# The last tile of a graph network's last step, made in two column halves

## The chip, the cores and the metric

The kernel runs on the 8 cores of one Trainium2 chip, each on its own batches, without traffic between them. Its time is the device time of the slowest core, in microseconds (us); a time is the median of several executions. A profile is one more execution, recorded by the hardware profiler on all cores, and the rows shown are those of the slowest one.

## The reference

The input `x` holds 32 batches of 256 nodes with 256 features, `adj` is a 256 x 256 matrix. A layer norm and a relu give h; three steps of a gated graph network follow, and the result is added to x:

```python
h = jnp.maximum(_layernorm(x, axis=-1), 0.0)
for _ in range(3):
    a_in = einsum('nm,bmd->bnd', adj, h); a_out = a_in
    av = concatenate([a_in, a_out], axis=-1)
    z = sigmoid(lin(av, w3_w, w3_b) + lin(h, u3_w, u3_b))
    r = sigmoid(lin(av, w4_w, w4_b) + lin(h, u3_w, u3_b))
    hv = tanh(lin(av, w5_w, w5_b) + lin(r * h, u5_w, u5_b))
    h = (1.0 - z) * h + z * hv
return x + h
```

As a_in and a_out are equal, the kernel adds the two halves of each weight w3, w4, w5 once.

## The kernel before, in words

Each core has four batches, in two groups of two. Each step of a group is a segment, six in all, and the two groups take turns. A group has 512 rows, and a row 256 features. In segments 0 to 4 the state lies turned, features on the partitions, 512 rows in the free dimension (KC = 2 chunks of 128 features). The last segment (`LAST`) makes hv the natural way round, rows on the partitions: RB = 4 tiles of 128 rows by D = 256 features, so that the results can be stored as they come.

Every matrix product is done in fp32r as three matmuls, hi by hi, hi by lo and lo by hi (`triple`, L311 to 315), each with its own weight load. A tile of hv takes two parts. The W5 part (`first_hv`, L547 to 550) multiplies the aggregated state by W5, KC = 2 triples of 256 columns, onto a bias that ScalarE copied into PSUM before (`bias_in_psum`, L698 and L700). The U5 part (L565 to 568) does the same with r * h and U5 and counts `hv_nat_done`. `ps_hv_nat(i)` says where tile i lies: tiles 0 and 1 in `ps_h`, 2 and 3 in `ps_a`.

The order on TensorE in the last segment is written out: W5 part of tile 0, the products of z, W5 parts of tiles 1 and 2, eight transposes of z into `ps_t` (L560), W5 part of tile 3, then the U5 parts of tiles 0 to 3. ScalarE makes tanh of each tile (L717). GpSimd makes `kept`, x less (z - 1) * h, four tiles one after the other (L306), from `zh_less_h`, which VectorE makes when z is turned (L944). VectorE then does z * hv of tile i (L959) and the result kept + z * hv of tile i - 1 (L954) by turns; the result of the last tile comes at the end. SP stores results 0 to 2 as they are counted in `y1_ready` (L275), ScalarE's queue the last one (L720). Waits and counts are semaphores written by hand; each engine takes its instructions in the order of the program.

Of the kernel before, what the change touches and what calls it, by code (L numbers as in the profile page):

```python
# [8 lines left out]
ALU = mybir.AluOpType  # L9
ACT = mybir.ActivationFunctionType  # L10
# [3 lines left out]
P = 128  # L14
# [3 lines left out]
SEGS = STEPS * GROUPS  # L18
# [4 lines left out]
ADJ, U3, W4, W5, W34, U5 = range(6)  # L23
# [4 lines left out]
def gnn_kernel(nc, x, adj_t, weights, bias_cols_in, bias_rows_in, out):  # L28
# [8 lines left out]


    _, _, RB, D = x.shape
    NCH = adj_t.shape[1]  # L40
    N = NCH * P
    GB = RB // NCH
    ROWS = RB * P
    KC = D // P
# [5 lines left out]
    with ExitStack() as ctx:  # L50
        def sb(name, shape, dt=F32):
            return ctx.enter_context(nc.sbuf_tensor(name, shape, dt))

        def psum(name, shape):
            return ctx.enter_context(nc.psum_tensor(name, shape, F32))

        def sem(name):
            return ctx.enter_context(nc.semaphore(name))
# [11 lines left out]
        mat_hi = sb("mat_hi", [P, 6, KC, D], F32R)  # L70
        mat_lo = sb("mat_lo", [P, 6, KC, D], F32R)
# [5 lines left out]
        bias_twice = sb("bias_twice", [P, 2, D])  # L77
# [11 lines left out]
        y_out = [sb(f"y_out{q}", [P, RB, D]) for q in range(GROUPS)]  # L89


        a_hi = sb("a_hi", [P, KC, ROWS], F32R)
        a_lo = sb("a_lo", [P, KC, ROWS], F32R)
        r = sb("r", [P, KC, ROWS])
        rh = sb("rh", [P, KC, ROWS])
        rh_hi = sb("rh_hi", [P, KC, ROWS], F32R)
        rh_lo = sb("rh_lo", [P, KC, ROWS], F32R)
# [15 lines left out]
        kept = sb("kept", [P, RB, D])  # L113
        hv_nat = sb("hv_nat", [P, RB, D])
        z_hv = sb("z_hv", [P, RB, D])


        ps_a = psum("ps_a", [P, KC, ROWS])
        ps_r = psum("ps_r", [P, KC, ROWS])
# [17 lines left out]
        bias_in_psum = sem("bias_in_psum")  # L137
# [24 lines left out]
        z_ready = sem("z_ready")  # L162
# [17 lines left out]
        kept_ready = sem("kept_ready")  # L180
        hv_nat_done = sem("hv_nat_done")
        hv_nat_ready = sem("hv_nat_ready")
        z_hv_ready = sem("z_hv_ready")
        y0_ready = sem("y0_ready")
        y1_ready = sem("y1_ready")
# [26 lines left out]
        def ps_z_nat(i):  # L212

            return ps_t[:, i // 2, (i % 2) * D:(i % 2 + 1) * D]

        def ps_hv_nat(i):


            return ps_h[:, i, 0:D] if i < 2 else ps_a[:, i % 2, D:2 * D]

        def move_source(k, w):

            return bounce[k].rearrange("(q i) w e -> w i q e", i=BK)[w]
# [11 lines left out]
        def _(sp):  # L235
# [19 lines left out]
            def move_in(s, k, parts):  # L255

                sp.wait_ge(bounced[k], 16 * (s + 1))
                for w in parts:
                    sp.dma_start(move_target(s % GROUPS, k, w), move_source(k, w)).then_inc(moved_in[k], 16)
# [50 lines left out]
        def _(pe):  # L310
            def triple(dst, st_hi, st_lo, mv_hi, mv_lo, first, last):  # L311

                pe.matmul(dst, st_hi, mv_hi, start=first, stop=False, skip_group_check=True)  # L313
                pe.matmul(dst, st_hi, mv_lo, start=False, stop=False, skip_group_check=True)  # L314
                return pe.matmul(dst, st_lo, mv_hi, start=False, stop=last, skip_group_check=True)  # L315
# [7 lines left out]
            def natural_product(i, mat, st_hi, st_lo, k, last):  # L323

                rows = slice(i * P, (i + 1) * P)
                return triple(ps_hv_nat(i), st_hi[:, k, rows], st_lo[:, k, rows],
                              mat_hi[:, mat, k, :], mat_lo[:, mat, k, :], False, last)

            def aggregate(q, c, b):

                cols = slice(c * P, (c + 1) * P)
                for m in range(NCH):
                    mm = triple(ps_a[:, c, b * N:(b + 1) * N],
                                nat_hi[q][:, b * NCH + m, cols], nat_lo[q][:, b * NCH + m, cols],
                                mat_hi[:, ADJ, m, :], mat_lo[:, ADJ, m, :], m == 0, m == NCH - 1)
                return mm
# [208 lines left out]

            def first_hv(i):

                pe.wait_ge(bias_in_psum, i // 2 + 1)
                for k in range(KC):
                    natural_product(i, W5, a_hi, a_lo, k, False)  # L550

            first_hv(0)
            z_product(LAST)
            first_hv(1)
            first_hv(2)
            for k in range(KC):

# [4 lines left out]
            first_hv(RB - 1)  # L562

            pe.wait_ge(rh_split, KC * SEGS)
            for i in range(RB):  # L565
                for k in range(KC):
                    mm = natural_product(i, U5, rh_hi, rh_lo, k, k == KC - 1)
                mm.then_inc(hv_nat_done, 1)


        @block.scalar
        def _(act):
# [76 lines left out]
            def round_natural(s, k):  # L649

                q = s % GROUPS
                act.wait_ge(moved_in[k], 16 * BP * (s + 1))
                nc.scalar.activation(chunk(nat_hi[q], k), moved_chunk(q, k), ACT.Copy).then_inc(nat_hi_ready, 1)  # L653
# [34 lines left out]
            for s in range(1, SEGS):  # L688
                round_a(s)
                if s == 1:  # L690
                    copy_turned(1, range(GB))
                if s < LAST:
                    round_state(s - 1)
                if s == LAST:

                    act.wait_ge(hv_ready, KC * LAST)
                    act.wait_ge(bias_twice_ready, 2)
                    nc.scalar.activation(ps_h[:, :, 0:D], bias_twice[:], ACT.Copy).then_inc(bias_in_psum, 1)  # L698
                    act.wait_ge(a_split, KC * SEGS)
                    nc.scalar.activation(ps_a[:, :, D:2 * D], bias_twice[:], ACT.Copy).then_inc(bias_in_psum, 1)  # L700
                make_r(s)
                round_rh(s)
                if s == LAST:

                    act.wait_ge(bounced[1], 16 * LAST)
                    for w in range(BP // 2, BP):
                        act.dma_start(move_target(0, 1, w), move_source(1, w)).then_inc(moved_in[1], 16)
                make_z(s)
                if s < LAST:

                    round_natural(s - 1, 0)
                    make_hv(s)
                    round_natural(s - 1, 1)
            for i in range(RB):

                act.wait_ge(hv_nat_done, i + 1)
                nc.scalar.activation(hv_nat[:, i], ps_hv_nat(i), ACT.Tanh).then_inc(hv_nat_ready, 1)  # L717

            act.wait_ge(y1_ready, RB)
            act.dma_start(out[1][:, RB - 1], y_out[1][:, RB - 1]).then_inc(y_stored, 16)  # L720


# [1 line left out]
        def _(dve):  # L724
# [225 lines left out]
            def make_result(i):  # L950

                dve.wait_ge(z_hv_ready, i + 1)
                dve.wait_ge(kept_ready, i + 1)
                nc.vector.tensor_tensor(y_out[1][:, i], kept[:, i], z_hv[:, i], ALU.add).then_inc(y1_ready, 1)  # L954

            for i in range(RB):

                dve.wait_ge(hv_nat_ready, i + 1)
                nc.vector.tensor_tensor(z_hv[:, i], ps_z_nat(i), hv_nat[:, i], ALU.mult).then_inc(z_hv_ready, 1)  # L959
                if i:  # L960
                    make_result(i - 1)
            make_result(RB - 1)


# [41 lines left out]
```

## Time and profile before

| what | us |
|---|---|
| median of 3 runs | 120.15 (120.05 to 120.37) |
| the profiled execution | 120.87 |
| its span, first to last instruction, slowest core (core 3) | 119.3 |
| spans of the eight cores | 117.0 to 119.3 |
| TensorE, matmuls: busy | 110.5 (93%) |
| TensorE, weight loads: busy | 93.2 (78%) |
| VectorE: busy | 81.9 (69%) |
| ScalarE: busy | 61.6 (52%) |
| GpSimd: busy | 8.4 (7%) |

The busy times are of the whole span. Matmuls and weight loads overlap, and the ends of matmuls are modelled, so steps from start to start say more than durations. In a timeline a row has the start, the time from the first start to the last end of the merged instructions, the engine, the line, what is written and read, the shape and the count; in brackets stands the idle time ahead of it and who ended it. PE is TensorE's matmuls, PEld its weight loads, DVE VectorE, ACT ScalarE, POOL GpSimd; a name with q is an engine's queue or sequencer.

### The profile page before, as it was taken

The numbers are of one execution on the slowest core, as the hardware profiler recorded it, in microseconds if no ns is written. First come the engines' busy times: TensorE is split into PE (matmuls) and PEld (weight loads), VectorE is DVE, ScalarE is ACT, GpSimd is POOL, SyncE is SP. The second block draws the span as 40 slices with busy tenths as digits, with TensorE's granted clock in tenths as the row PEclk, the third lists the DMA queues.
The fourth block names the chain that finished last, engine by engine and source line by source line (L and its number), as shares of the span: only waits on it lengthen the run. The fifth ranks groups of instructions, "written<-read, shape, count | busy, mean of one in ns | idle before, by whom it ended". The sixth has DMA issues, their size and how long they took to land.

```text
span 119.3 us, 1959 instructions; the slowest of 8 cores (117.0 to 119.3 us)
## 1 busy us (share of the span) xinstructions
PE 110.5 (93%) x577; PEld 93.2 (78%) x577; DVE 81.9 (69%) x150; ACT 61.6 (52%) x102; POOL 8.4 (7%) x16
## 2 busy tenths in 40 slices
PE   4954999999999999999999999999999999999960
PEld 3733898778988778988888978888987789888950
DVE  0465899954698836997427997148987079947682
ACT  3152485759943766256364267263564472566040
POOL 4110500230000000000000000000000000000350
PEclk9999999999999999999999999999999999999997
DMA  1899542000002440024510033500225300254404
GB/s 61 143 275 338 171 80 79 5 0 3 0 0 87 157 109 5 0 88 140 156 55 0 0 117 111 132 0 0 86 92 114 68 3 0 88 149 114 179 9 170
DMA packets 9802, 10.09 MB, mean 85 GB/s; under 512 B 1216, under 2 KB 7104, under 8 KB 9792
## 3 DMA queue, kind: packets, MB, share of 16 engines
q1 hardware_dynamic: 9216, 9.45, 26.7%
q0 software_dynamic: 144, 0.26, 1.4%
q10 hardware_dynamic: 432, 0.26, 0.8%
q8 instruction: 5, 0.08, 0.3%
q14 instruction: 5, 0.04, 0.1%
HBM read 6.30 MB, written 3.67 MB: 84 GB/s over the span
## 4 chain that ended last, share of the span: by engine, by line
PE 84%; DMA 7%; DVE 2%; issue 1%; SPq 1%; POOLq 1%; ACT 1%; DVEq 1%; POOL 0%; ACTq 0%
PE ps_r L313 12%; PE ps_r L314 12%; PE ps_r L315 12%; PE ps_h L315 7%; DMA u_nat<-dram_u 7%; PE ps_h L314 7%; PE ps_h L313 7%; PE ps_r L401 5%; PE ps_h L401 5%; PE ps_a L314 4%; PE ps_a L315 4%; PE ps_a L313 4%; PE ps_r L388 3%; PE ps_a L367 1%; PE ps_t L356 1%
## 5 line engine op out<-in xcount | busy, mean ns | idle before, releaser
L845 DVE TENSOR_TENSOR nat_lo<-moved,nat_hi 128x512 fp32r<-128x512 f32 x8 | 5.5, 692 | 15.6 <-ACT nat_hi L653 15.6
L313 PE MATMUL ps_r<-a_hi,mat_hi 128*128 128x512 f32 x40 | 15.9, 397 | 0.0
L314 PE MATMUL ps_r<-a_lo,mat_hi 128*128 128x512 f32 x40 | 15.9, 397 | 0.0
L315 PE MATMUL ps_r<-a_hi,mat_lo 128*128 128x512 f32 x40 | 15.8, 395 | 0.0
L612 ACT ACTIVATE a_hi<-ps_a 128x512 fp32r<-128x512 f32 x12 | 7.0, 603 | 12.7 <-PE ps_a L315 12.7
L634 ACT ACTIVATE z<-ps_r,bias_z 128x512 f32<-128x512 f32 x12 | 8.1, 687 | 10.1 <-PE ps_r L315 9.6
L313 PE MATMUL ps_a<-mat_hi,nat_hi 128*128 128x256 f32 x40 | 11.3, 283 | 0.0
L315 PE MATMUL ps_a<-mat_hi,nat_lo 128*128 128x256 f32 x40 | 11.3, 282 | 0.0
L314 PE MATMUL ps_a<-mat_lo,nat_hi 128*128 128x256 f32 x40 | 11.3, 281 | 0.0
L620 ACT ACTIVATE r<-ps_r,bias_r 128x512 f32<-128x512 f32 x12 | 8.1, 687 | 5.1 <-PE ps_r L315 3.8
L802 DVE TENSOR_TENSOR rh<-r,hT 128x512 f32<-128x512 f32 x12 | 8.1, 685 | 3.1 <-ACT r L620 3.0
L315 PEld LDWEIGHTS ps_r<-a_hi,mat_lo 128*128 128x128 f32 x40 | 7.5, 188 | 1.9
L313 PEld LDWEIGHTS ps_r<-a_hi,mat_hi 128*128 128x128 f32 x40 | 7.5, 188 | 1.8
L306 POOL TENSOR_TENSOR kept<-x_in,zh_less_h 128x256 f32<-128x256 f32 x4 | 2.8, 744 | 87.3 <-DVE zh_less_h L944 87.3
L626 ACT ACTIVATE rh_hi<-rh 128x512 fp32r<-128x512 f32 x12 | 7.6, 633 | 2.5 <-DVE rh L802 2.3
L314 PEld LDWEIGHTS ps_r<-a_lo,mat_hi 128*128 128x128 f32 x40 | 7.5, 188 | 1.7
L807 DVE TENSOR_TENSOR rh_lo<-rh,rh_hi 128x512 fp32r<-128x512 f32 x12 | 8.2, 690 | 0.8 <-ACT rh_hi L626 0.2
L640 ACT ACTIVATE hv<-ps_h,bias_h 128x512 f32<-128x512 f32 x10 | 6.8, 695 | 3.4 <-PE ps_h L315 3.4
L795 DVE TENSOR_TENSOR a_lo<-ps_a,a_hi 128x512 fp32r<-128x512 f32 x12 | 8.0, 676 | 0.5 <-ACT a_hi L612 0.2
L313 PE MATMUL ps_r<-hT_hi,mat_hi 128*128 128x512 f32 x20 | 8.0, 399 | 0.0
L314 PE MATMUL ps_r<-hT_lo,mat_hi 128*128 128x512 f32 x20 | 7.9, 397 | 0.0
L315 PE MATMUL ps_r<-hT_hi,mat_lo 128*128 128x512 f32 x20 | 7.9, 395 | 0.0
(132 smaller groups left out, 254.0 us busy)
## 6 DMA issues: line engine op xcount, KB each, us to landing
bounce<-blocks SPq DMA_DIRECT2D x10, 256.0 KB, 2.0
moved<-bounce SPq DMA_DIRECT2D x38, 64.0 KB, 2.2
w_nat<-dram_w SPq DMA_DIRECT2D x2, 512.0 KB, 9.4
u_nat<-dram_u SPq DMA_DIRECT2D x2, 256.0 KB, 5.4
x_in<-dram_x SPq DMA_DIRECT2D x1, 512.0 KB, 9.9
dram_out<-y_out SPq DMA_DIRECT2D x1, 512.0 KB, 3.4
dram_out<-y_out SPq DMA_DIRECT2D x3, 128.0 KB, 1.9
x_in<-dram_x SPq DMA_DIRECT2D x2, 128.0 KB, 2.8
```

What stands on the lines that cost most here:

```text
L313: pe.matmul(dst, st_hi, mv_hi, start=first, stop=False, skip_group_check=True)
L314: pe.matmul(dst, st_hi, mv_lo, start=False, stop=False, skip_group_check=True)
L315: return pe.matmul(dst, st_lo, mv_hi, start=False, stop=last, skip_group_check=True)
L401: return pe.matmul(dst[:, o, :], st[:, mat, k, o * P:(o + 1) * P], mv[:, k, :], start=start, stop=stop, skip_group_check=True)
L612: nc.scalar.activation(a_hi[:, c, :], ps_a[:, c, :], ACT.Copy).then_inc(a_hi_ready, 1)
L620: nc.scalar.activation(r[:, o, :], ps_r[:, o, :], ACT.Sigmoid, bias=bias_r[:, o:o + 1]).then_inc(r_ready, 1)
L626: nc.scalar.activation(rh_hi[:, c, :], rh[:, c, :], ACT.Copy).then_inc(rh_hi_ready, 1)
L634: nc.scalar.activation(z[:, o, :], ps_r[:, o, :], ACT.Sigmoid, bias=bias_z[:, o:o + 1]).then_inc(z_ready, 1)
L640: nc.scalar.activation(hv[:, o, :], ps_h[:, o, :], ACT.Tanh, bias=bias_h[:, o:o + 1]).then_inc(hv_ready, 1)
L795: nc.vector.tensor_tensor(a_lo[:, c, :], ps_a[:, c, :], bits(a_hi[:, c, :]), ALU.subtract).then_inc(a_split, 1)
L802: nc.vector.tensor_tensor(rh[:, c, :], r[:, c, :], hT[q][:, c, :], ALU.mult).then_inc(rh_ready, 1)
L807: nc.vector.tensor_tensor(rh_lo[:, c, :], rh[:, c, :], bits(rh_hi[:, c, :]), ALU.subtract).then_inc(rh_split, 1)
```

## The change

Tile 3 of the last segment is made in two halves of 128 columns. Half 0 stays in `ps_a` (its first 128 columns there), half 1 goes to a bank of `ps_r`, which z has been read from by then. Both parts of its products run over half 0 first and half 1 after it. ScalarE copies the bias of half 1 into `ps_r` after the second z, and TensorE's W5 part of tile 3 waits for this third copy. Tanh, z * hv and result of tile 3 are each done on half tiles; the order on VectorE is: z * hv of half 0, result 2, z * hv of half 1, result of half 0, result of half 1. Each half counts, so the last store waits for RB + 1 results. The store itself is whole.

```diff
+        def ps_hv_half(half):
+            return ps_a[:, 1, D:D + P] if half == 0 else ps_r[:, 0, P:2 * P]
...
+            def half_product(half, mat, st_hi, st_lo, k, last):
+                rows = slice((RB - 1) * P, RB * P)
+                cols = slice(half * P, (half + 1) * P)
+                return triple(ps_hv_half(half), st_hi[:, k, rows], st_lo[:, k, rows],
+                              mat_hi[:, mat, k, cols], mat_lo[:, mat, k, cols], False, last)
...
             def first_hv(i):
-                pe.wait_ge(bias_in_psum, i // 2 + 1)
-                for k in range(KC):
-                    natural_product(i, W5, a_hi, a_lo, k, False)
+                pe.wait_ge(bias_in_psum, i // 2 + 1 if i < RB - 1 else 3)
+                if i == RB - 1:
+                    for half in range(2):
+                        for k in range(KC):
+                            half_product(half, W5, a_hi, a_lo, k, False)
+                else:
+                    for k in range(KC):
+                        natural_product(i, W5, a_hi, a_lo, k, False)
...
-            for i in range(RB):
+            for i in range(RB - 1):
                 for k in range(KC):
                     mm = natural_product(i, U5, rh_hi, rh_lo, k, k == KC - 1)
                 mm.then_inc(hv_nat_done, 1)
+            for half in range(2):
+                for k in range(KC):
+                    mm = half_product(half, U5, rh_hi, rh_lo, k, k == KC - 1)
+                mm.then_inc(hv_nat_done, 1)
...
-            for i in range(RB):
+            act.wait_ge(z_ready, KC * SEGS)
+            nc.scalar.activation(ps_r[:, 0, P:2 * P], bias_twice[:, 0, P:2 * P], ACT.Copy).then_inc(bias_in_psum, 1)
+            for i in range(RB - 1):
                 act.wait_ge(hv_nat_done, i + 1)
                 nc.scalar.activation(hv_nat[:, i], ps_hv_nat(i), ACT.Tanh).then_inc(hv_nat_ready, 1)
-            act.wait_ge(y1_ready, RB)
+            for half in range(2):
+                act.wait_ge(hv_nat_done, RB + half)
+                nc.scalar.activation(hv_nat[:, RB - 1, half * P:(half + 1) * P], ps_hv_half(half),
+                                     ACT.Tanh).then_inc(hv_nat_ready, 1)
+            act.wait_ge(y1_ready, RB + 1)
...
+            def half_z_hv(half):
+                cols = slice(half * P, (half + 1) * P)
+                dve.wait_ge(hv_nat_ready, RB + half)
+                nc.vector.tensor_tensor(z_hv[:, RB - 1, cols], ps_z_nat(RB - 1)[:, cols], hv_nat[:, RB - 1, cols],
+                                        ALU.mult).then_inc(z_hv_ready, 1)
+            def half_result(half):
+                cols = slice(half * P, (half + 1) * P)
+                dve.wait_ge(z_hv_ready, RB + half)
+                dve.wait_ge(kept_ready, RB)
+                nc.vector.tensor_tensor(y_out[1][:, RB - 1, cols], kept[:, RB - 1, cols], z_hv[:, RB - 1, cols],
+                                        ALU.add).then_inc(y1_ready, 1)
-            for i in range(RB):
+            for i in range(RB - 1):
                 dve.wait_ge(hv_nat_ready, i + 1)
                 nc.vector.tensor_tensor(z_hv[:, i], ps_z_nat(i), hv_nat[:, i], ALU.mult).then_inc(z_hv_ready, 1)
                 if i:
                     make_result(i - 1)
-            make_result(RB - 1)
+            half_z_hv(0)
+            make_result(RB - 2)
+            half_z_hv(1)
+            half_result(0)
+            half_result(1)
```

## Rows read from the trace of the kernel before

**Rows 1.** Spans of the cores with their mean granted clock, slowest and fastest.
```profile
core 3: 119.3 us, clock 0.993
...
core 4: 117.0 us, clock 0.991
```

**Rows 2.** Chain of waits, 105 us to the end: start, us, what.
```profile
113.21 1.19 POOLq L50
...
115.95 0.41 DVE z_hv L959
```

**Rows 3.** Timeline of VectorE from 108 us.
```profile
113.59 0.42 DVE L959 TENSOR_TENSOR z_hv<-ps_t,hv_nat 128x256 f32<-128x256 f32 x1 [0.50 <-ACT hv_nat L717]
...
114.66 0.70 DVE L954 TENSOR_TENSOR y_out<-kept,z_hv 128x256 f32<-128x256 f32 x1
115.29 0.41 DVE L959 TENSOR_TENSOR z_hv<-ps_t,hv_nat 128x256 f32<-128x256 f32 x1
115.62 0.41 DVE L954 TENSOR_TENSOR y_out<-kept,z_hv 128x256 f32<-128x256 f32 x1
115.95 0.41 DVE L959 TENSOR_TENSOR z_hv<-ps_t,hv_nat 128x256 f32<-128x256 f32 x1
116.29 0.74 DVE L954 TENSOR_TENSOR y_out<-kept,z_hv 128x256 f32<-128x256 f32 x2
```

**Rows 4.** Timeline of GpSimd from 108 us.
```profile
112.25 2.83 POOL L306 TENSOR_TENSOR kept<-x_in,zh_less_h 128x256 f32<-128x256 f32 x4 [87.25 <-DVE zh_less_h L944]
```

**Rows 5.** Timeline of ScalarE and its queue from 108 us.
```profile
109.36 0.69 ACT L634 ACTIVATE z<-ps_r,bias_z 128x512 f32<-128x512 f32 x1 [0.19 <-PE ps_r L315]
113.11 0.39 ACT L717 ACTIVATE hv_nat<-ps_h 128x256 f32<-128x256 f32 x1 [3.05 <-PE ps_h L315]
...
115.26 0.38 ACT L717 ACTIVATE hv_nat<-ps_a 128x256 f32<-128x256 f32 x1 [0.33 <-PE ps_a L315]
117.11 0.39 ACTq L720 DMA_DIRECT2D dram_out<-y_out  x1
```

**Rows 6.** Timeline of all engines from 108 us, the matmuls.
```profile
108.41 0.40 PE L313 MATMUL ps_r<-a_hi,mat_hi 128*128 128x512 f32 x1
...
108.64 0.39 PE L314 MATMUL ps_r<-a_lo,mat_hi 128*128 128x512 f32 x1
...
110.54 1.03 PE L560 MATMUL ps_t<-ident,z 128*128 128x128 f32 x8
...
111.33 0.37 PE L313 MATMUL ps_a<-mat_hi,a_hi 128*128 128x256 f32 x1
...
112.13 0.28 PE L313 MATMUL ps_h<-mat_hi,rh_hi 128*128 128x256 f32 x1
...
114.29 0.28 PE L313 MATMUL ps_a<-mat_hi,rh_hi 128*128 128x256 f32 x1
...
114.89 0.27 PE L315 MATMUL ps_a<-mat_hi,rh_lo 128*128 128x256 f32 x1
```

**Rows 7.** Groups by shape on TensorE: busy us, mean ns of one, idle before.
```profile
L560 PE MATMUL ps_t<-ident,z 128*128 128x128 f32 x8 | 1.0, 272 | 0.0
```

**Rows 8.** Busy time by stretch: PE, PEld, DVE, ACT, POOL, granted clock, DMA share, GB/s.
```profile
112.10:115.20 3.10, 3.07 (x26) 2.86 (x24) 2.30 (x7) 1.16 (x3) 2.83 (x4) 1.00 0.29 116
```

**Rows 9.** The page, part 5: busy us, mean ns of one, idle before.
```profile
L612 ACT ACTIVATE a_hi<-ps_a 128x512 fp32r<-128x512 f32 x12 | 7.0, 603 | 12.7 <-PE ps_a L315 12.7
```

**Rows 10.** Timeline of VectorE, 88 to 101 us.
```profile
97.41 0.69 DVE L813 TENSOR_TENSOR delta<-hv,hT 128x512 f32<-128x512 f32 x1
98.20 0.69 DVE L819 TENSOR_TENSOR delta<-z,delta 128x512 f32<-128x512 f32 x1
...
100.02 0.69 DVE L825 TENSOR_TENSOR hT<-hT,delta 128x512 f32<-128x512 f32 x1
100.62 0.69 DVE L819 TENSOR_TENSOR delta<-z,delta 128x512 f32<-128x512 f32 x1
```

**Rows 11.** DMA issues from 115 us: KB each, median us to landing.
```profile
dram_out<-y_out SPq DMA_DIRECT2D x3, 128.0 KB, 1.9
```

## The prediction

> **What bounds the kernel now.** I read the spans of the cores first, then the chain of waits over the last 15 us, then each engine's timeline there, because the change touches only work of the last segment. Core 3 is the slowest at 119.3 us and the fastest stands at 117.0 [rows 1]. The reader is to see that the eight cores differ in when they come to the tail; the tail itself is the same on all of them, so I work it out on core 3 and take its shift for the whole. The profiled execution took 120.87 us, the median of the timed runs is 120.15: a shift found in the profile is added to the median.
>
> The chain of waits ends on VectorE: its last stretch is z*hv and result, and ahead of it stands a stretch of GpSimd, not of TensorE [rows 2]. The DVE timeline says why. The first result (L954) starts at 114.66 and takes 0.70 us, its later fellows 0.41 [rows 3]. GpSimd's four `kept` end at 112.25 + 2.83 = 115.08 [rows 4], and the first result ends at 115.36, 0.28 after. I read that as a hold: this addition of two SBUF tensors makes no way until GpSimd is done, while z*hv, with one operand in PSUM, passed beside it at 0.42. VectorE then has a backlog: z*hv at 115.29 and 115.95 with a result between them, two results from 116.29, all at a pitch of 0.33 us, the last of them ending at 116.29 + 0.74 = 117.03 [rows 3]. ScalarE issues the last store at 117.11 [rows 5].
>
> TensorE is not quite on this path. Its last product starts at 114.89 [rows 6], the last tanh runs 115.26 to 115.64 [rows 5]; z*hv follows a tanh by 0.09 where it waits for one (113.11 + 0.39 = 113.50, then 113.59 [rows 3, 5]), so the last could start at 115.73, and starts at 115.95. TensorE's slack is 0.22 us.
>
> **The change, part by part.** *Products.* Tile 3 has six matmuls of 256 columns in the W5 part and six in the U5 part; each six become twelve of 128 columns, with as many weight loads, for the weights are loaded again for the second half. What a 256-column one costs: tile 3 of U5 goes from 114.29 to 114.89 in five steps, 0.12 each [rows 6]; over tiles, 112.13 to 114.29 in 18 steps is 0.120. At 512 columns a step is 0.23 (108.41 to 108.64). No row shows a 128-column product of this type. From below: 256 columns more cost 0.114, so 128 fewer would save 0.057 and leave 0.062. From above, near: no saving at all, 0.120. From above, far: the costliest step of any product here, 0.23. The nearest row is the eight transposes, which load 128x128 weights and stream 128 columns: they are busy for 1.03 us from 110.54 [rows 6], one takes 0.27 [rows 7], so seven steps fill 0.76 and one is 0.11. That is hardly under the 0.12 of twice the columns, as if the weight load set the step. I take 0.11. The clock granted in the U5 stretch is 1.00, the 2.4 GHz level [rows 8], so the clock has no part in it.
>
> The Trainium skill gives other prices (TensorE: Matmul & The Clock Gate, section Back-to-back issue gap): about 81 ns for each pair of weight load and matmul at 128 columns. By it the twelve would take 0.97 and the end would fall to the second rival below. The transposes' 0.11 speaks against it for four-byte operands; no row shows it for these products.
>
> By 0.11 the W5 part of tile 3 goes from 6 x 0.12 = 0.72 to 12 x 0.11 = 1.32, that is 0.60 more. It stands before all U5 products, so tiles 0, 1 and 2 are each 0.60 later. The U5 part of tile 3: the first half is done after 0.66 instead of 0.72, the second another 0.66 later.
>
> *The third bias copy.* One ScalarE copy into `ps_r`, after the second z. ScalarE is free from 109.36 + 0.69 = 110.05 and stood idle 3.05 us before 113.11 [rows 5]. A copy of 512 columns takes 0.603 [rows 9], so this one at most 0.6, done by 110.75 with 0.1 for the wait; TensorE wants it at 111.33, behind the transposes [rows 6]. The new wait of TensorE holds nothing: cost 0. Were that cover gone, all U5 products stand behind the wait and every 0.1 costs 0.1.
>
> *Tanh on halves.* 512 columns 0.603 [rows 9], 256 columns 0.385 (0.39 and 0.38 [rows 5]): 0.00085 per column, so 0.276 for 128. Two instead of one, in ScalarE's idle time between tiles (0.33 before each).
>
> *z\*hv and result on halves.* At 512 columns VectorE's step is 0.60 (100.02 to 100.62 [rows 10]), at 256 it is 0.333 [rows 3]: 0.00105 per column, 0.198 for 128. Durations go from 0.41 to about 0.28. Two instructions more than before, each with a fixed part of 0.064: 0.13 us of VectorE's time. The bounds: no fixed part (0), or none saved (0.27). A result behind its own z*hv waits: the nearest dependent pair is delta to zdelta, 97.41 + 0.69 = 98.10 to 98.20, 0.10 [rows 10]; here there are two waits ahead, so 0.10 to 0.25; I take 0.17.
>
> *The sum, in core 3's times.* U5 of tile 3 starts at 114.29 + 0.60 = 114.89. First half: last matmul at 114.89 + 5 x 0.11 = 115.44, tanh 0.37 behind it as now (114.89 to 115.26): 115.81 to 116.09. Second half: last matmul at 115.44 + 0.66 = 116.10, tanh 116.47 to 116.75. VectorE: z*hv of tiles 0 and 1 at 113.59 + 0.60 = 114.19 and, a tile of 0.72 later, 114.91; the first result at 115.24, after GpSimd's end and so no longer held. Tile 2's tanh is two tiles behind the first, 113.11 + 0.60 + 1.44 = 115.15 to 115.54; its z*hv at 115.63, result 1 at 115.96, the first half's z*hv at 116.29, result 2 at 116.49. The second half's z*hv can be at 116.82 by VectorE's queue and at 116.75 + 0.09 = 116.84 by its tanh. It ends at 117.12, with the first half's result behind it in the queue, and the second half's result runs 117.29 to 117.56. Against 117.03 that is 0.53 us later. Queued behind the waiting z*hv are only the two half results and, through them, the last store; results 0 to 2 and their stores are out by then.
>
> *The store.* ScalarE's last issue moves with the end. The wait goes to 5 instead of 4 and SP's three stores stay at 1 to 3. A store of 128 KB lands after 1.9 us [rows 11]. Now 0.6 us instead of 0.35 lie between the third and the fourth, so they meet less: a gain of 0 to 0.1. I take 0.
>
> Forecast: 120.87 + 0.53 = 121.40 for the profiled execution, 120.15 + 0.53 = **120.68** for the median, 120.7 rounded, slower by 0.4%. Its own range: at 0.12 per product 24 x 0.01 = 0.24 more, and 0.08 for the longer wait, to 121.0; 0.1 less for the store, 0.07 for the shorter wait and 0.1 for a step a little under 0.11, to 120.4.
>
> **The rivals.** *Narrow products are so much cheaper that TensorE stays hidden* (this one ends not slower by what can be told). For it: streaming alone would take 0.062. Against it: the transposes' 0.11. The Trainium skill's 81 ns (TensorE: Matmul & The Clock Gate, Back-to-back issue gap) lies on this side too. The case decides at the point where the second half's z*hv waits for VectorE's queue and not for tanh. With the first result held as now, VectorE's queue gives z*hv 2 at 115.29, result 1 at 115.62, the first half's z*hv at 115.95, result 2 at 116.15, the second half's z*hv at 116.48; tanh would allow 116.84 - 24 x (0.11 - p), which is 116.48 at a step p of 0.095. Below that the end is 116.48 + 0.28 + 0.17 + 0.27 = 117.20, 0.17 later: 120.3. With no fixed part in the two added VectorE instructions (0.13) and 0.1 to 0.2 won at the store and the wait it comes to 120.0. The backlog behind GpSimd is VectorE's, and halves make it longer, not shorter.
>
> *Narrow products are dearer than wide ones.* For it: no row shows one, and their type is another than the transposes'. Against it: from 512 to 256 columns the step fell with the columns. At the far bound, 0.23 per product, it is 24 x 0.12 = 2.9 more than forecast: 120.7 + 2.9 = 123.6, and TensorE would be the whole tail. The Trainium skill says (FP8 and Floating Point Precision, section TensorE Precision Notes) that true FP32 takes 4 passes through the array; the 0.12 of 256 columns, about one column for each period of the 2.4 GHz level, shows a single pass here.
>
> *The tail gets shorter, as halves suggest*: the first half's tanh, z*hv and result lie under the second half's products, and the chain behind the last product is 0.11 + 0.14 + 0.14 = 0.39 shorter. That needs VectorE without backlog and products at 0.06: 120.15 - 0.39 = 119.76 at best. Against it stand the held first result and the order in which results 1 and 2 lie between.
>
> **How the numbers follow.** Forecast 0.56, cheap products 0.23, dear products 0.17, shorter tail 0.04. About 0.3% (0.36 us) is what a measurement of this kernel can tell from no change. Slower by more, above 120.51: 0.48 of the forecast, whose own range begins at 120.4, the 0.17, and 0.01 of the cheap case, 0.66. Faster, under 119.79: 0.04. Between: 0.30. The range takes the forecast's own and the cheap case, from 120.0 to 121.2, about 0.79; the dear case is left out, as it lies far off.
>
> **What would show it.** The step of the 128-column products, 0.11. Tile 0's tanh 0.6 later behind the transposes than now (113.11 - 110.54 = 2.57, so 3.2). The first result at 0.41, no longer 0.70. VectorE idle ahead of the second half's z*hv for a moment, ended by its tanh. From the transposes' first start to the last result's end 117.03 - 110.54 = 6.49 now, 7.0 then. The prediction is wrong if the step is under 0.095 and VectorE runs back to back from GpSimd's end to the last result, or if the step is 0.2.

## The result and the profile after

| what | before | changed |
|---|---|---|
| median, us | 120.04 (119.80 to 121.29, 20 runs) | 120.79 (120.20 to 123.78, 20 runs) |
| ratio of the times, 95% interval | 1 | 1.0057 (1.0038 to 1.0075) |
| profiled execution, us | 120.87 | 121.53 |
| spans of the cores, us | 117.0 to 119.3 | 117.7 to 119.9 |

The change makes the kernel slower by 0.57%, which is 0.68 us (0.46 to 0.90). Forecast were 120.7 and 0.53 us. (Executions more than 1.5% above the fastest, such as the highest time of the table, are left out of the ratio.)

The cores reach the last segment at different times, in the profile before up to 2.3 us apart (the second z starts at 107.05 on the first of them and at 109.36 on the last), and this makes up the spread of the spans. So the traces are compared by a shorter measure, the *tail*: from the start of ScalarE's second z of the last segment to the issue of the last store. Before, it was 117.11 - 109.36 = 7.75 us [rows 5]; on six of the other seven cores it was 7.74 or 7.75, on core 0, where `kept` came 0.3 late, 8.03. So the tail is not quite the same on all cores, as the prediction had taken it to be.

The timeline of TensorE in the changed kernel, slowest core (core 4):

```profile
110.56 1.04 PE L576 MATMUL ps_t<-ident,z 128*128 128x128 f32 x8
...
111.36 0.31 PE L317 MATMUL ps_a<-mat_hi,a_hi 128*128 128x128 f32 x1
...
111.61 0.27 PE L319 MATMUL ps_a<-mat_hi,a_lo 128*128 128x128 f32 x1
...
111.72 0.27 PE L317 MATMUL ps_a<-mat_hi,a_hi 128*128 128x128 f32 x1
...
112.73 0.33 PE L317 MATMUL ps_h<-mat_hi,rh_hi 128*128 128x256 f32 x1
...
114.93 0.23 PE L317 MATMUL ps_a<-mat_hi,rh_hi 128*128 128x128 f32 x1
...
114.99 0.27 PE L318 MATMUL ps_a<-mat_lo,rh_hi 128*128 128x128 f32 x1
...
115.10 0.28 PE L319 MATMUL ps_a<-mat_hi,rh_lo 128*128 128x128 f32 x1
...
116.11 0.28 PE L319 MATMUL ps_r<-mat_hi,rh_lo 128*128 128x128 f32 x1
```

Against [rows 6] the reader is to see two things. The narrow products step by 0.11, hardly less than the 0.12 of twice their columns. And the first of the U5 part, behind wide products, steps by 0.06 only (114.93 to 114.99). The W5 part of tile 3 takes 112.73 - 111.36 = 1.37 instead of 0.80.

ScalarE and its queue:

```profile
109.39 0.69 ACT L654 ACTIVATE z<-ps_r,bias_z 128x512 f32<-128x512 f32 x1 [0.19 <-PE ps_r L319]
110.17 0.28 ACT L735 ACTIVATE ps_r<-bias_twice 128x128 f32<-128x128 f32 x1
113.75 0.39 ACT L739 ACTIVATE hv_nat<-ps_h 128x256 f32<-128x256 f32 x1 [3.30 <-PE ps_h L319]
...
115.19 0.39 ACT L739 ACTIVATE hv_nat<-ps_a 128x256 f32<-128x256 f32 x1 [0.33 <-PE ps_a L319]
115.81 0.28 ACT L743 ACTIVATE hv_nat<-ps_a 128x128 f32<-128x128 f32 x1 [0.24 <-PE ps_a L319]
116.48 0.28 ACT L743 ACTIVATE hv_nat<-ps_r 128x128 f32<-128x128 f32 x1 [0.39 <-PE ps_r L319]
117.71 0.39 ACTq L747 DMA_DIRECT2D dram_out<-y_out  x1
```

The tail is 117.71 - 109.39 = 8.32, 0.57 longer than before [rows 5]. The wait ahead of each tanh is ended by TensorE's products. The third bias copy lies in ScalarE's idle time, ended at 110.45 and wanted at 111.36.

VectorE, and GpSimd under it:

```profile
114.24 0.42 DVE L1001 TENSOR_TENSOR z_hv<-ps_t,hv_nat 128x256 f32<-128x256 f32 x1 [1.11 <-ACT hv_nat L739]
...
115.30 0.41 DVE L981 TENSOR_TENSOR y_out<-kept,z_hv 128x256 f32<-128x256 f32 x1
115.67 0.42 DVE L1001 TENSOR_TENSOR z_hv<-ps_t,hv_nat 128x256 f32<-128x256 f32 x1
...
116.35 0.28 DVE L987 TENSOR_TENSOR z_hv<-ps_t,hv_nat 128x128 f32<-128x128 f32 x1
116.55 0.41 DVE L981 TENSOR_TENSOR y_out<-kept,z_hv 128x256 f32<-128x256 f32 x1
116.88 0.28 DVE L987 TENSOR_TENSOR z_hv<-ps_t,hv_nat 128x128 f32<-128x128 f32 x1
117.08 0.55 DVE L995 TENSOR_TENSOR y_out<-kept,z_hv 128x128 f32<-128x128 f32 x2
```

```profile
112.28 2.83 POOL L310 TENSOR_TENSOR kept<-x_in,zh_less_h 128x256 f32<-128x256 f32 x4 [87.39 <-DVE zh_less_h L971]
```

The first result now comes behind GpSimd's end (115.11) and takes 0.41, where it took 0.70 [rows 3]. On core 1 of the same profile the last block that a DMA moves for `zh_less_h` landed late (a *late block* below) and `kept` ended at 114.46; the first result came at 114.00 and took 0.75. It was held again, to 0.29 behind GpSimd, and the tail there is 8.60. The other seven cores have 8.32 or 8.33.

### The profile page after: what moved, and what is told of

Its sections match the earlier page's. It is cut to its first block, busy times and chain, and to the rows that moved or that the text cites. A ratio compares the mean times of both kernels' runs of the same rounds, so it can differ in the third digit from the quotient of the medians.

```text
span 119.9 us, 1992 instructions; the slowest of 8 cores (117.7 to 119.9 us)
## 1 busy us (share of the span) xinstructions
PE 112.9 (94%) x589; PEld 96.4 (80%) x589; DVE 81.7 (68%) x152; ACT 62.1 (52%) x104; POOL 8.4 (7%) x16
## 4 chain that ended last, share of the span: by engine, by line
PE 87%; DMA 5%; issue 2%; DVE 1%; ACT 1%; SPq 1%; DVEq 0%; ACTq 0%
PE ps_r L318 12%; PE ps_r L317 12%; PE ps_r L319 12%; PE ps_h L319 7%; PE ps_h L317 7%; PE ps_h L318 7%; DMA adj_nat<-dram_adj_t 5%; PE ps_r L412 5%; PE ps_h L412 5%; PE ps_a L319 4%; PE ps_a L318 4%; PE ps_a L317 4%; PE ps_a L378 3%; PE ps_r L399 3%; PE ps_t L367 1%
```

## The experiments

In each, the tail is that of the profile's slowest core, with that of others where a late block sets them apart, and the ratio is to the kernel before on the same chip. Effects of half a per cent are told by the tails, which agree to 0.03 between the cores without a late block; the ratios' intervals are wider than that. Each interval holds the shift of its tail, but most of them alone would not tell one version from another.

| run | tail, us | less before | ratio (95% interval) |
|---|---|---|---|
| before | 7.75 | | 1 |
| changed | 8.32 | 0.57 | 1.0057 (1.0038 to 1.0075) |
| narrow products alone | 8.75 | 1.00 | 1.0059 (1.0032 to 1.0086) |
| halves behind whole products | 7.94 (slowest core, late block: 8.05) | 0.19 | 0.999 (0.9951 to 1.003) |
| narrow products in U5 alone | 8.13 | 0.38 | 1.0004 (0.9973 to 1.0035) |
| transposes earlier, from before | 7.56 | -0.19 | 0.9984 (0.9955 to 1.0013) |
| transposes earlier, from changed | 8.31 | 0.56 | 1.0113 (1.0024 to 1.0202) |
| four quarters of 64 columns | 11.39 | 3.64 | two executions, no ratio |
| 64 weight columns | 9.04 | 1.29 | 1.0093 (1.0039 to 1.0147) |
| more on GpSimd | 8.14 | 0.39 | 1.007 (1.0026 to 1.0113) |

**Narrow products alone.** Tile 3's products in halves as in the change, in one bank; what follows them whole, as before (the W5 part is cut in the same way):

```diff
+            def part_product(n, parts, mat, st_hi, st_lo, k, last):
...
-            for i in range(RB):
+            for i in range(RB - 1):
                 for k in range(KC):
                     mm = natural_product(i, U5, rh_hi, rh_lo, k, k == KC - 1)
                 mm.then_inc(hv_nat_done, 1)
+            for n in range(2):
+                for k in range(KC):
+                    mm = part_product(n, 2, U5, rh_hi, rh_lo, k, k == KC - 1)
+            mm.then_inc(hv_nat_done, 1)
```

> The kernel before with only tile 3's products in two column halves (12 and 12 matmuls of 128 columns, both halves in the tile's own bank); tanh, z*hv and result stay whole and wait for the second half. The tail is measured from the start of ScalarE's second z to the issue of the last store: 7.75 us before (109.36 to 117.11), 8.32 in the changed kernel (109.39 to 117.71). Theory, narrow products cost 0.11 a step whatever their columns: tile 3's last product 1.2 us later, whole tanh and z*hv behind it, tail 8.7, time about 1.0 us over before, which is 0.4 more than the changed kernel: the halves behind the products give that back. Rival, the loss lies in the added VectorE and ScalarE instructions: tail about 7.8, time as before.

Measured, ScalarE and its queue on the slowest core:

```profile
108.23 0.69 ACT L650 ACTIVATE z<-ps_r,bias_z 128x512 f32<-128x512 f32 x1 [0.19 <-PE ps_r L315]
...
115.33 0.38 ACT L733 ACTIVATE hv_nat<-ps_a 128x256 f32<-128x256 f32 x1 [0.91 <-PE ps_a L315]
116.98 0.39 ACTq L736 DMA_DIRECT2D dram_out<-y_out  x1
```

The tail is 8.75: the whole loss, and 0.43 more than the change has, is there with the products alone. The last product starts 6.72 behind the second z, as in the change (116.11 - 109.39), so the other bank and the third copy add nothing there. The halves behind the products win 0.43 back. This rests on the tails: the time's interval reaches up to the 1.00 us (0.83%), but its ratio, 1.0059, is not to be told from the change's.

**Halves behind whole products.** The change with its products whole again, in one bank and without the third copy; both half tanh wait for the whole:

```diff
-            return ps_a[:, 1, D:D + P] if half == 0 else ps_r[:, 0, P:2 * P]
+            return ps_a[:, 1, D + half * P:D + (half + 1) * P]
...
-                act.wait_ge(hv_nat_done, RB + half)
+                act.wait_ge(hv_nat_done, RB)
```

> The changed kernel with tile 3's products whole again (256 columns, one bank, no third bias copy), and tanh, z*hv and result still in halves, both halves waiting for the whole product. Theory, VectorE's queue behind GpSimd sets the end once products are hidden, and two more instructions lengthen it: tail 7.9, time 0.1 to 0.2 over before, products' loss gone. Rival, halves shorten the chain behind the last product: tail 7.4 to 7.5, 0.3 under before. In both, first result held (about 0.70) as before.

Measured, VectorE on the slowest core (core 5; there `kept` is 0.1 late and the tail 8.05, on the seven others 7.93 to 7.95):

```profile
114.88 0.28 DVE L976 TENSOR_TENSOR z_hv<-ps_t,hv_nat 128x128 f32<-128x128 f32 x1
115.08 0.41 DVE L970 TENSOR_TENSOR y_out<-kept,z_hv 128x256 f32<-128x256 f32 x1
115.41 0.28 DVE L976 TENSOR_TENSOR z_hv<-ps_t,hv_nat 128x128 f32<-128x128 f32 x1
115.61 0.55 DVE L984 TENSOR_TENSOR y_out<-kept,z_hv 128x128 f32<-128x128 f32 x2
```

VectorE has no gap but the last result's wait for its own z*hv, and its two added instructions with that wait cost 0.19. With wide products the halves lose: there is nothing to win behind a product that VectorE's queue hides. The time, at 0.999, tells no change.

**Narrow products in U5 alone.** As the first, with the W5 part whole.

> The kernel before with only the U5 part of tile 3 in narrow products (12 matmuls of 128 columns, same bank), all the rest whole. Theory: TensorE ends 0.60 to 0.62 later, of which its slack of 0.22 hides a part, so the last z*hv starts 0.4 later: tail 8.1, time 0.35 to 0.4 over before. Rival, no slack because TensorE already sets the end: 0.6 over. Rival, the W5 part's delay of all tiles is what costs: no change.

Measured, ScalarE and its queue, and TensorE's last product, on core 0:

```profile
108.11 0.69 ACT L645 ACTIVATE z<-ps_r,bias_z 128x512 f32<-128x512 f32 x1 [0.18 <-PE ps_r L315]
...
116.25 0.39 ACTq L731 DMA_DIRECT2D dram_out<-y_out  x1
```

```profile
114.22 0.28 PE L315 MATMUL ps_a<-mat_hi,rh_lo 128*128 128x128 f32 x1
```

The tail is 8.13 on all cores but for 0.01. TensorE's last product starts 0.58 later (6.11 after the second z instead of 5.53) and 0.38 reach the end: a slack of 0.20. With 1.19 later, as in the first experiment (6.72), 1.00 reach it: again 0.19 hidden.

**Transposes earlier.** One line of TensorE's order, in the kernel before and in the changed one:

```diff
             first_hv(1)
-            first_hv(2)
             for k in range(KC):
...
             t.then_inc(z_turned, 1)
+            first_hv(2)
             first_hv(RB - 1)
```

> The kernel before with one change of order on TensorE: the eight transposes of z stand ahead of tile 2's W5 part. They end 0.7 us earlier, so zh_less_h and GpSimd's kept can start up to 0.7 earlier (less where VectorE still waits for the last moved block). Theory, GpSimd's work holds the first result and so sets VectorE's backlog: on cores with GpSimd earlier by 0.4 or more the first result takes 0.41 instead of 0.70, and the end is then set by tanh of tile 3: tail 7.5, 0.23 less; time 0.1 to 0.25 under before, as cores with a late block gain less. Rival, the hold is VectorE's own (write order, its waits): first result stays at 0.70 and the tail at 7.75.

> The changed kernel with the eight transposes ahead of tile 2's W5 part. In the kernel before this order took the hold away and 0.19 off the tail. Theory, in the changed kernel TensorE sets the end and no result is held any more: tail 8.3, within 0.05 of the changed kernel, 0.4% to 0.6% over before. Rival, VectorE's backlog behind GpSimd still counts: tail 8.1 or less.

From the kernel before, slowest core: ScalarE and its queue, VectorE, GpSimd.

```profile
108.00 0.69 ACT L634 ACTIVATE z<-ps_r,bias_z 128x512 f32<-128x512 f32 x1 [0.19 <-PE ps_r L315]
...
113.91 0.38 ACT L717 ACTIVATE hv_nat<-ps_a 128x256 f32<-128x256 f32 x1 [0.33 <-PE ps_a L315]
115.56 0.39 ACTq L720 DMA_DIRECT2D dram_out<-y_out  x1
```

```profile
113.30 0.43 DVE L954 TENSOR_TENSOR y_out<-kept,z_hv 128x256 f32<-128x256 f32 x1
...
114.39 0.42 DVE L959 TENSOR_TENSOR z_hv<-ps_t,hv_nat 128x256 f32<-128x256 f32 x1
```

```profile
110.62 2.82 POOL L306 TENSOR_TENSOR kept<-x_in,zh_less_h 128x256 f32<-128x256 f32 x4 [86.97 <-DVE zh_less_h L944]
```

GpSimd ends at 113.44, the first result takes 0.43, and the last z*hv starts at 114.39, 0.10 behind its tanh: the slack of TensorE is gone and the tail is 0.19 shorter (7.56 or 7.57 on six cores, 7.63 and 7.65 on two with late blocks). The time went down by 0.16%, which its interval does not tell from nothing; it is the one version here whose tail beats that of both kernels. From the changed kernel the same line moves nothing (8.31 to 8.34 on all cores): TensorE sets the end there. Its time, from four executions, lies between 0.2% and 2.0% over before, where 0.4% to 0.6% was expected.

**What sets the step of a narrow product.** Tile 3 in four quarters of 64 columns, and tile 3 in 2 x 2 blocks of 64 weight columns by 128 moving columns (its blocks all go to partitions 0 to 63, so tile 3's sums are mixed and half its rows left out). In the loops of the first experiment, for both parts:

```diff
-            for n in range(2):
+            for n in range(4):
                 for k in range(KC):
-                    mm = part_product(n, 2, U5, rh_hi, rh_lo, k, k == KC - 1)
+                    mm = part_product(n, 4, U5, rh_hi, rh_lo, k, k == KC - 1)
```

and for the blocks:

```diff
+                rows = slice((RB - 1) * P + v * 64, (RB - 1) * P + (v + 1) * 64)
+                cols = slice(n * P, (n + 1) * P)
+                return triple(ps_a[0:64, 1, D + n * P:D + (n + 1) * P], st_hi[:, k, rows], st_lo[:, k, rows],
+                              mat_hi[:, mat, k, cols], mat_lo[:, mat, k, cols], False, last)
```

> The kernel before with tile 3's products in four column quarters (24 and 24 matmuls of 64 columns, same bank), all the rest whole. Halves in this place (128 columns) gave a step of 0.11 and a tail of 8.74 us from the second z to the last store. Theory, below some 256 columns the step is set by the weight load and no longer by the columns: step 0.11 again, each part 24 x 0.11 = 2.64 instead of 0.72, tail 7.75 - 0.22 + 3.84 = 11.4. Rival, narrow fp32r products stream at half rate (128 columns in 0.107): step 0.056, 24 of them as long as the 12 halves, tail 8.7.

> The kernel before with tile 3's products in 2 x 2 blocks, 64 rows (weight columns) by 128 moving columns, 24 and 24 matmuls; all blocks are written to partitions 0 to 63, so tile 3's sums are mixed and its rows 64 to 127 are left out; the rest is whole. Theory, the weight load sets the step and goes with the columns of the weights: 64 of them, step 0.06, tail 8.7 as with halves. Rival, any small fp32r matmul costs a fixed 0.11: tail 11.4.

TensorE with quarters, then with blocks:

```profile
111.16 0.28 PE L313 MATMUL ps_a<-mat_hi,a_hi 128*128 128x64 f32 x1
111.27 0.28 PE L314 MATMUL ps_a<-mat_lo,a_hi 128*128 128x64 f32 x1
...
114.74 0.19 PE L313 MATMUL ps_a<-mat_hi,rh_hi 128*128 128x64 f32 x1
114.77 0.27 PE L314 MATMUL ps_a<-mat_lo,rh_hi 128*128 128x64 f32 x1
...
117.22 0.28 PE L315 MATMUL ps_a<-mat_hi,rh_lo 128*128 128x64 f32 x1
```

```profile
110.77 0.22 PE L313 MATMUL ps_a<-mat_hi,a_hi 128*64 128x128 f32 x1
110.83 0.22 PE L314 MATMUL ps_a<-mat_lo,a_hi 128*64 128x128 f32 x1
```

A quarter steps by 0.11 like a half; with half the weight columns, 128 moving columns step by 0.06. So the 0.11 is no fixed cost of an instruction. Nor is it the moving columns: the first quarter of the U5 part, behind wide products, steps by 0.03 (114.74 to 114.77), the first half by 0.06. In a row of products with 128 weight columns a step is 0.11, however few columns each moves, and what is left to set it is the load of the weights. The 0.06 of the blocks is also what 128 moving columns took in that first half; so it shows that a load of 64 columns takes no longer, not that it takes half.

The quarters' tail is 11.39 as expected. The blocks' was expected at 8.7, as with halves, and is 9.04. Their last product starts 7.06 after the second z, 0.34 later than with halves: the W5 part takes 1.52 and not 1.37, as 24 steps of 0.06 are 1.43 and the first step is 0.14, and the U5 part takes 0.19 more from its first product to its last. The tanh follows that product by 0.32, with halves by 0.38, so 0.29 reach the end.

The Trainium skill (TensorE: Matmul & The Clock Gate, section LDWEIGHTS) has the load's time in ns as the weight's columns divided by 1.2; an estimate from that is 107 ns for 128 columns and 53 for 64. The 0.11 agrees, and the 0.06 does not speak against it.

**More on GpSimd.** Two subtractions more behind `kept`, into a tile nobody reads:

```diff
+            for n in range(2):
+                nc.gpsimd.tensor_tensor(spare[:, n], x_in[1][:, n], x_in[1][:, n + 2], ALU.subtract)
```

> The kernel before with two more subtractions on GpSimd behind the four of kept, into a tile that nobody reads; GpSimd is then busy 1.4 us longer, to about 7.1 us after the second z. Theory as predicted, the first result is held until all of GpSimd's work is done: it ends at 7.4 instead of 6.0, the tail grows by 1.4 to 9.15. Rival, the hold is for one GpSimd instruction at a time, the one that runs when VectorE's addition comes, and the other way round: first result 0.70 as before, GpSimd's fifth waits for it, later results may be held again, tail 7.75 to 8.5. No hold at all: tail 7.75 and all results alike.

VectorE, then GpSimd, slowest core:

```profile
114.35 0.70 DVE L957 TENSOR_TENSOR y_out<-kept,z_hv 128x256 f32<-128x256 f32 x1
114.98 0.41 DVE L962 TENSOR_TENSOR z_hv<-ps_t,hv_nat 128x256 f32<-128x256 f32 x1
115.31 0.61 DVE L957 TENSOR_TENSOR y_out<-kept,z_hv 128x256 f32<-128x256 f32 x1
```

```profile
111.94 2.83 POOL L307 TENSOR_TENSOR kept<-x_in,zh_less_h 128x256 f32<-128x256 f32 x4 [87.24 <-DVE zh_less_h L947]
114.74 1.77 POOL L309 TENSOR_TENSOR spare<-x_in 128x256 f32<-128x256 f32 x2
```

The first result is held 0.70 as before, not until GpSimd's last instruction at 116.51; the second is held a little too, 0.61, and GpSimd's two spend 1.77 instead of some 1.4. They take turns, an instruction at a time. The tail grew by 0.39 to 8.14, within the rival's 7.75 to 8.5; by the prediction's reading it would have been 9.15.

## Why the prediction came out

**The products' step, the term that carries the sum: right.** Forecast 0.11 from the transposes [rows 6, 7]; measured 0.11 in both parts. Tile 0's tanh was forecast 0.60 later; it stands 113.75 - 109.39 = 4.36 behind the second z, against 113.11 - 109.36 = 3.75 [rows 5], so 0.61. The last product was forecast at 116.10 in core 3's times; it starts at 6.72 behind the second z, which is 116.08 there. That it came so near is in part luck: the first U5 step of tile 0, behind narrow products, took 0.17 and not 0.12, and the first narrow one of the U5 part 0.06 and not 0.11, neither of them forecast. That the weight load is the cause was a guess then, and quarters and blocks leave no other.

**The bias copy and the new wait at no cost: right.** 0.28 long, done 0.9 before it is wanted; and the last product comes no earlier without them, in the first experiment.

**Half instructions: right.** 0.28 for tanh and for z*hv, as worked out; the last result's own wait was 117.08 + 0.55 - 0.28 = 117.35 after 117.16, so 0.19, where 0.17 was taken.

**The first result no longer held: right on seven cores** (0.41 to 0.46) and wrong on core 1, where `kept` was late. The prediction took the tail to be the same on all cores; a block that is late enough makes it longer, 8.03 against 7.75 before and 8.60 against 8.32 in the change.

**VectorE idle ahead of the last z*hv: not seen.** Forecast were 116.82 by its queue and 116.84 by tanh, so near that the step told nothing. Measured, the queue gets there at 116.88 (result 2 at 116.55 and a pitch of 0.33), and tanh would allow 116.48 + 0.28 + 0.09 = 116.85. What set the tie is TensorE all the same: the queue in turn stands behind z*hv of tile 2 at 115.67, which is tanh's end at 115.58 and 0.09. The changed kernel with its transposes earlier shows it, since it moved nothing.

**The reading of the hold: wrong in its extent.** The prediction said that the first result makes no way until GpSimd is done. It waits for the instruction that is running, the fourth `kept` by chance; more work behind it does not hold it longer. The sum did not hang on it, as in both readings the first result is free once it comes after 115.08.

**The sum: right in size.** Forecast 0.53, the tail grew by 0.57; of the 0.04, 0.01 is the last z*hv, which starts at 116.85 in core 3's times where 116.84 was forecast, and 0.02 the last result's own wait; the rest is rounding. The time rose by 0.68, with an interval of 0.46 to 0.90 that holds both. What the 0.1 between tail and time is, the runs can't tell: it is less than the cores' scatter in reaching the tail. That the changed kernel's median, 120.79, lies 0.1 from the forecast 120.68 is in part luck too: the kernel before came out 0.11 lower than the 120.15 that the sum started from, and the shift 0.15 larger. No gain at the store showed: from its issue to the end of the span it is 2.2 on the slowest core before and after.

**The rivals.** Cheap products (the first rival; the prediction once calls it the second) fell at the step of 0.11, against a bound of 0.095. So did the 81 ns that the Trainium skill gives for pairs at 128 columns (TensorE: Matmul & The Clock Gate, Back-to-back issue gap): these took 0.11. The rival's condition was met the other way, by hiding the products again, and gave the end worked out for it (0.19 over before measured, 0.17 forecast). Dear products fell at the step as well. The shorter tail has its 0.39 in it: halves win 0.43 back from narrow products. But they had to lose 1.00 first.

## What to carry to other kernels

Before a tile is cut along the moving side (the columns that stream through, here 256), look for the step of the narrowest product in the trace and what weights it loads: in these four-byte products with 128 weight columns the pieces cost 0.11 us each, so cutting 256 columns in two nearly doubled the tile's time on TensorE, and where the engine's slack is 0.2 us most of that comes out at the end. Halving the chain behind a product is worth the half chain (0.4 here) only if the cut itself costs less and the engines behind it have no queue. Here the better place was another: what held VectorE's queue was GpSimd, and a line of order that let GpSimd begin earlier took 0.19 off the tail without a new instruction, too little for the time to show.

## What was not expected of the hardware

VectorE's addition of two SBUF tensors and GpSimd's subtraction hold each other up, one instruction at a time and in both directions. In the kernel before with the transposes earlier, core 5, the first result came just ahead of the fourth `kept` (VectorE, then the last two of GpSimd):

```profile
112.74 0.41 DVE L954 TENSOR_TENSOR y_out<-kept,z_hv 128x256 f32<-128x256 f32 x1
...
113.46 0.56 DVE L954 TENSOR_TENSOR y_out<-kept,z_hv 128x256 f32<-128x256 f32 x1
```

```profile
112.09 1.65 POOL L306 TENSOR_TENSOR kept<-x_in,zh_less_h 128x256 f32<-128x256 f32 x2
```

Here GpSimd's instruction is the one that is held: the two take 1.65, where the two ahead of them took 1.43. It ends at 113.74, and the second result, begun at 113.46, ends 0.28 behind it. The Trainium skill has the two share an SBUF interface (GPSIMD Engine Reference, section Key points), with contention for VectorE instructions of two SBUF inputs; these rows agree, and z*hv, with one input in PSUM, ran beside GpSimd at 0.42.
